# Output products of a quadratic attention: head by head, or alternately for the two heads of a step

## The diff under test

The two loops around the output matmuls change places. The eight matmuls and their operands stay the same; their order was head 0 chunks 0 to 3, head 1 chunks 0 to 3, and is now chunk 0 of head 0, chunk 0 of head 1, chunk 1 of head 0, and so on.

```diff
             pe.matmul(out[0:HEAD2 + V1, :], kv_tail[:, s, :], featT[:, s % 2, 2 * FCH, :], start=True, stop=False, skip_group_check=True)
-            for hh in range(2):
-                for c in range(FCH):
+            for c in range(FCH):
+                for hh in range(2):
                     ins = pe.matmul(out[HEAD2 * hh:HEAD2 * hh + V1, :], kvm[:, 2 * s + hh, c, :], featT[:, s % 2, hh * FCH + c, :],
                                     start=False, stop=(c == FCH - 1), skip_group_check=True)
             ins.then_inc(y_made, 1)
```

## The program it belongs to

```python
qn = _normalize(q) * (scale * temperature)          # 8 heads of 32
kn = _normalize(k) * scale
kv_mod = jnp.einsum('bhni,bhnj,bhne->bhije', kn, kn, vN)     # vN has 33 columns: ones and v
kv = jnp.einsum('bhnd,bhne->bhde', kn, vN)
y = A * jnp.einsum('bhni,bhnj,bhije->bhne', qn, qn, kv_mod) \
    + scale ** 2 * Bc * jnp.einsum('bhnd,bhde->bhne', qn, kv) + scale ** 4 * Cc * vsum
y_norm, y = (y[..., :1], y[..., 1:])
y = y / y_norm
```

## The kernel as it stood

| | |
|---|---|
| time, median of 3 (range) | 4582.01 us (4570.98 to 4592.66) |
| profiled execution: time, span | 4580.94 us, 4578.7 us |
| mean granted TensorE clock | 0.851 |
| busy share PE, PEld, DVE, ACT, POOL | 75%, 54%, 59%, 26%, 68% |
| matmuls of the changed lines (L1807) | 3136 records, first at 2190.2 us, last at 3380.6 us |

### One profiled run, no edit

How to read it: one execution, slowest core, us unless ns; L and a number is a source line. 1 busy time by engine, 2 the same in 40 slices (tenths; PEclk the granted TensorE clock), 3 DMA queues, 4 the chain that set the end, 5 groups by cost and what they waited for, 6 DMA issues and landing times. The chain is left out here.

```text
span 4578.7 us, 86128 instructions
## 1 busy us (share of the span) xinstructions
PE 3418.1 (75%) x24677; PEld 2490.1 (54%) x24677; DVE 2702.0 (59%) x5895; ACT 1193.3 (26%) x3363; POOL 3108.9 (68%) x3244
## 2 busy tenths in 40 slices
PE   4545755377878777887999999999987326777774
PEld 1212322244555554554888888888875215666664
DVE  8997055466666666666676667667764435434122
ACT  1111221011111111111444444444431013323221
POOL 7898788388888888888888888888888120230232
PEclk7565665699898898888999999999998658889998
DMA  1101221133533434434333333333333224565575
GB/s 59 43 35 44 69 63 58 61 100 101 149 101 100 148 100 127 120 100 148 102 100 100 102 100 101 101 101 99 101 98 95 64 96 132 173 201 172 172 229 163
DMA packets 301487, 495.57 MB, mean 108 GB/s; under 512 B 76744, under 2 KB 215814, under 8 KB 300736
## 3 DMA queue, kind: packets, MB, share of 16 engines
q0 software_dynamic: 94960, 262.48, 20.5%
q1 hardware_dynamic: 199396, 225.34, 16.0%
q10 hardware_dynamic: 7020, 6.40, 0.5%
HBM read 393.60 MB, written 97.27 MB: 107 GB/s over the span
## 5 line engine op out<-in xcount | busy, mean ns | idle before, releaser
L800 POOL DMA_INDIRECT room<-table,room x1760 | 2076.9, 1180 | 473.8 <-issue 445.3
L1762 PE MATMUL bank<-room 128*128 128x260 f32 x3520 | 984.8, 429 | 77.8 <-DVE room L1338 76.6
L1762 PEld LDWEIGHTS bank<-room 128*128 128x128 f32 x3520 | 709.4, 212 | 235.8 <-DVE room L1338 98.1
L1338 DVE TENSOR_TENSOR room<-room 128x1024 f32<-128x1024 f32 x440 | 537.6, 1222 | 328.6 <-ACT room L970 327.3
L1738 PE MATMUL bank<-ident,room 128*128 128x128 f32 x1760 | 304.6, 298 | 270.9 <-DVE room L1317 269.2
L1358 DVE TENSOR_TENSOR room<-room 128x1024 f32<-128x1024 f32 x392 | 476.9, 1217 | 0.0
L962 ACT ACTIVATE OHT<-bank 128x512 bf16<-128x512 f32 x440 | 262.7, 597 | 651.5 <-PE bank L1738 651.5
L1738 PEld LDWEIGHTS bank<-ident,room 128*128 128x128 f32 x1760 | 194.4, 146 | 340.6 <-DVE room L1317 198.8
L1329 DVE TENSOR_TENSOR room<-bank,room 128x16 f32<-128x16 f32 x440 | 75.6, 172 | 510.0 <-DMA room<-table,room 230.6
L1616 DVE TENSOR_TENSOR room<-bank,room 128x256 f32<-128x256 f32 x119 | 50.6, 425 | 484.0 <-PE bank L1957 466.4
L1685 PE MATMUL bank<-room 128*128 128x264 f32 (+1 forms) x588 | 320.1, 686 | 0.0
(11 more groups left out here) (276 smaller groups left out, 5473.1 us busy)
## 6 DMA issues: line engine op xcount, KB each, us to landing
room<-in_W1x SPq DMA_DIRECT2D x119, 514.0 KB, 3.8
room<-table,room POOLq DMA_INDIRECT x1760
kv_dram<-room SPq DMA_DIRECT2D x49, 324.0 KB, 2.2
room<-kv_dram SPq DMA_DIRECT2D x196, 81.0 KB
room<-xs_dram SPq DMA_DIRECT2D x119, 128.0 KB, 3.8
y_dram<-room SPq DMA_DIRECT2D x119, 128.0 KB, 2.2
xs_dram<-room SPq DMA_DIRECT2D x10, 1408.0 KB
q_dram<-room SPq DMA_DIRECT2D x49, 192.0 KB, 1.9
```

The lines of the kernel that those rows point to most:

```text
L800: pool.indirect_dma_start(G[:, k.slot, u, :], None, table, bass.IndirectOffsetOnAxis(ap=ixbuf[:, k.slot, u:u + 1].bitcast(I32), axis=0)).t ...
L1338: dve.tensor_tensor(Gw[:, h, :, 0:C].rearrange("p u (h d) -> p u h d", h=GH), G[:, s, :, 0:C].rearrange("p u (h d) -> p u h d", h=GH), ove ...
L1762: ins = pe.matmul(pbank[1 + h][:, 0:TW], OH[:, s, u, :], Gw[:, h, u, :], start=(u == 0), stop=(u == U - 1))
```

## Forecast, written ahead of the run

TensorE was taken to bound the output stretch, with GpSimd's gathers at 6.06 us a step bounding it after 0.045 us saved per step: 196 x 0.045 = 9 us, so 4573 us, eight times in ten 4540 to 4600.

## Measured

The edit hardly moved the run time (+0.25%).

The changed kernel took 4593.77 us (median of 42 runs) beside 4581.65 us for the kernel before (42 runs): ratio 1.0025, 95% interval 1.0016 to 1.0034. It is slower, by about 12 us, though TensorE does the changed part in a third less time.

What follows compares the result with a forecast made beforehand.

Steps and rivals of the forecast that it cites:

- TensorE bounded the stretch before, at 6.105 us a step.: Loop of the output matmuls, 2190 to 3381 us: TensorE shows no wait and repeats a four-step lap of 24.42 us.
- Matmuls whose outputs lie in different column halves overlap, and alternation makes more of them.: The 16 records of a step: 1.46 us fall to about 0.8 to 0.9, 118 us over 196 steps if TensorE stayed bound.
- The gathers then bound the stretch at 6.06 us, 9 us less in all.: Output stretch: after the first 0.045 us saved per step, GpSimd's gathers bound it; 196 x 0.045 = 9 us.
- Faster by over 0.5% only if the gathers fall under 5.99 us once TensorE's order no longer decides when VectorE works.: Output stretch: a larger gain needs gathers under 5.99 us a step with VectorE working beside them; chance of over 0.5% faster 0.22.
- The granted clock may sink.: As TensorE then waits, its clock may go from 1.00 towards the kvm stretch's 0.90, which only eats slack.
- Slower if alternation keeps weights from being loaded behind a running matmul, 107 to 114 ns a record, 4645 us.: Output matmuls: 16 x 20 ns = 0.32 us more a step, 63 us in all; chance of over 0.5% slower 0.12.

## Afterwards

### Why the prediction missed the direction

The main cause of the measured outcome: the change makes TensorE faster by 0.46 us a step, but the stretch is then paced by GpSimd's gathers, and they pass at 6.16 us a step when they pace it, against 6.085 us on average when TensorE did (6.105 in its steady pattern). 196 steps times 0.075 us are 15 us by these averages; the stretch itself grew by 8.1 us in one trace and 6.7 us in another, since its first and last steps differ, of the 9 to 12 us by which the kernel became slower in two series of runs (4593.77 us for 4581.65 us, ratio 1.0025, 95% interval 1.0016 to 1.0034; 4591.28 us for 4582.73 us). The forecast was 4573 us; the 9 us less that it was made of became 12 us more, so that the time lies in the forecast's wide range (4540 to 4600 us) and within 0.5% of before, but not for its reasons.

- *TensorE bounded the stretch before, at 6.105 us a step.* Right. With VectorE's two large products issued in halves, so that gathers are held less, the old order stayed at 4581.44 us (4582.73 us without the halves) and GpSimd waited for slots, while the alternating order with the same halves took 4492.08 us.
- *Matmuls whose outputs lie in different column halves overlap, and alternation makes more of them.* Right in kind: the 16 records took 1.00 us for 1.46 us. The estimate of 0.8 to 0.9 us was too good: the starts do fit into 0.80 us, in pairs 109 ns apart, but the 0.20 us from the last start to the next group stayed. That is 77 ns for each of the six added meetings of the two heads. The Trainium skill, "TensorE: Matmul & The Clock Gate", section "Part 3: Packing small matmuls — row/col tiling", says that matmuls in different column groups of the array run together; the 62.5 ns a record for 91 ns agree with that.
- *The gathers then bound the stretch at 6.06 us, 9 us less in all.* This is the step that failed. That they would bound it was right; VectorE's idle time between 2200 and 3370 us moved from in front of the weighing, behind ScalarE (320.3 us), to in front of the adding of scores, behind landing gathers (224.0 us, and 118.9 us put down to issue). The 6.06 us was wrong twice. It was counted in one window of 200 us of the stretch that builds kvm, as 132 gathers; the mean of that stretch, over steps 8 to 195, was 6.12 us. And it was taken for GpSimd's own speed, as no wait stood beside it. A gather alone takes 0.95 us, four with their gaps and a copy some 5.1 us a step. The other 1.0 to 1.1 us is time in which a gather stands still because a VectorE instruction with two SBUF inputs is running, and the profile books it as busy. How much it is depends on the place of VectorE's work beside the gathers, and the change moved that.
- *Faster by over 0.5% only if the gathers fall under 5.99 us once TensorE's order no longer decides when VectorE works.* The dependence was named, but only as a chance of gain; it went the other way. After the change VectorE starts on a step when its rows have landed, one-hot, weighing and features run back to back for 3.0 us, and the fourth gather of a step took 1689 ns on average for 1186 ns, while the first fell from 1513 to 990 ns.
- *The granted clock may sink.* It stayed at 1.00.
- *Slower if alternation keeps weights from being loaded behind a running matmul, 107 to 114 ns a record, 4645 us.* Not so, a record took 62.5 ns, and the kernel became slower by another way: with three useless matmuls behind the eight, which brought TensorE back to about 6.1 us a step, the alternating kernel took 4581.12 us, 10 us less than without them. The step of the gathers was 6.065 us then, though the matmuls alternated.

Why TensorE's old pace and the gathers' own pace agreed so closely before, with a wait on neither side, is argued and not shown by itself: a gather that comes early or late meets another part of VectorE's instructions, and its hold changes until both keep step. No run shifted VectorE's work alone while the pace stayed free.

### What to carry to other kernels

An engine that shows no wait may still be slowed by a neighbour within its busy time: compare the mean duration of its instructions (1.20 us here) with the shortest (0.94 us) before taking its rate for a floor. When the gain on one engine is gone, look at what the next one is held by: here the 0.46 us a step were worth nothing, and 90 us (of 4582) once VectorE's two 1.22 us instructions were cut in half. A change that only hands the bound to an engine held in this way can lose: here the place in the step where the two meet moved, and a step of GpSimd took 6.16 us for 6.085 us. That it settles at a worse place is no rule; this is one case.

### What the runs showed of the hardware that was not expected

- Gathers issued by GpSimd are held by VectorE instructions with two SBUF inputs (one-hot 0.69 us, products 1.22 us): they end 0.81 to 0.86 us behind the end of the instruction, and are up to 1.98 us long for 0.95 us. One with an input in PSUM (0.43 us, 66 meetings) held none. VectorE is not held in turn: 93 products that began inside a free gather took 1.21 to 1.22 us, like the rest. The small index copy on GpSimd is held too: 0.35 us for 0.19 us.
- A held gather gets in at the end of the running instruction even when the next one follows at once, so two halves of 0.69 us hold it far less than one of 1.22 us, though they keep VectorE busy longer in sum: in the alternating kernel the four gathers of a step went from 4801 to 4254 ns.
- Useless matmuls (0.50 us a step from their start to that of the next group) behind the alternating output matmuls made the changed kernel 10 us faster (4581.12 us for 4591.28 us).
